# A quantized feed-forward with gate and up two steps ahead, down results in the turned rows' spare columns, and its last step finished on VectorE

**Profile.** One profiled execution on the slowest core, in us unless ns is written; L12 is line 12 of the kernel. 1 busy time (PEld: TensorE's weight loads), 2 busy tenths in 40 slices (PEclk: granted clock), 3 DMA queues, 4 the chain that ended last, 5 costly groups with the idle time before them and its releaser, 6 DMA issues.

```text
span 1264.4 us, 17047 instructions
## 1 busy us (share of the span) xinstructions
PE 1128.7 (89%) x6055; PEld 588.6 (47%) x6055; DVE 904.6 (72%) x1756; ACT 879.9 (70%) x1150; POOL 628.3 (50%) x463
## 2 busy tenths in 40 slices
PE   6999999999999999987888888799997999985765
PEld 3444444444444444432233332277775676653444
DVE  6776667766766677657888978546746786878885
ACT  2999999999989998992666767655564677733411
POOL 2877777777766777694454645014330300054232
PEclk9999999999999999996889989999998999997877
DMA  7200000000000000020000000000001000000000
GB/s 177 68 1 1 1 1 1 1 1 1 1 1 1 1 1 1 1 68 1 18 1 1 1 1 1 2 1 1 1 2 63 1 1 1 1 1 0 1 9 25
DMA packets 25695, 14.48 MB, mean 11 GB/s; under 512 B 14622, under 2 KB 24460, under 8 KB 25484
## 3 DMA queue, kind: packets, MB, share of 16 engines
q1 hardware_dynamic: 25612, 13.39, 3.8%
HBM read 12.34 MB, written 1.05 MB: 11 GB/s over the span
## 4 chain that ended last, share of the span: by engine, by line
PE 32%; POOL 31%; issue 20%; DVE 15%; ACT 1%; POOLq 0%; DMA 0%; ACTq 0%; DVEq 0%
DVE ARENA L1170 6%; POOL ARENA L2729 6%; POOL ARENA L2727 6%; POOL ARENA L2723 6%; PE PS L1041 5%; POOL WQ L2740 3%; POOL ARENA L2753 3%; PE PS L911 3%; PE PS L1425 2%; PE PS L1015 2%; PE PS L843 2%; PE PS L1449 2%; PE PS L1416 2%; PE PS L859 2%; POOL WQ L2742 2%
## 5 line engine op out<-in xcount | busy, mean ns | idle before, releaser
L2579 DVE TENSOR_SCALAR ARENA<-PS,ARENA 128x512 f32<-128x512 f32 x256 | 174.6, 745 | 55.8 <-PE PS L2216 55.2
L1170 DVE TENSOR_REDUCE ARENA<-PS 128x1 f32<-128x512 f32 x256 | 160.9, 684 | 28.1 <-PE PS L859 27.6
L1086 ACT ACTIVATE ARENA<-PS 128x1024 f32<-128x1024 f32 x128 | 128.9, 1026 | 61.8 <-PE PS L897 61.5
L2397 ACT ACTIVATE ARENA<-ARENA 128x2048 f32<-128x2048 f32 x64 | 122.2, 1912 | 59.1 <-DVE ARENA L2579 58.8
L2216 PE MATMUL PS<-ARENA 64*128 64x512 f32 x512 | 130.2, 628 | 0.0
L2404 ACT ACTIVATE ARENA<-ARENA,consts_sb 128x2048 f32<-128x2048 f32 x64 | 124.7, 1996 | 0.4
L2226 PE MATMUL PS<-ARENA 128*64 128x512 f32 x512 | 118.6, 605 | 1.3 <-issue 1.3
L2410 ACT ACTIVATE ARENA<-ARENA 128x2048 f32<-128x2048 f32 x64 | 118.5, 1900 | 0.0
L1351 POOL TENSOR_TENSOR ARENA<-ARENA 128x512 f32<-128x512 f32 x32 | 40.7, 1273 | 121.4 <-DVE ARENA L1309 120.9
L2736 POOL TENSOR_SCALAR WQ<-ARENA,consts_sb 128x512 bf16<-128x512 f32 x32 | 22.3, 696 | 153.2 <-DVE ARENA L2555 153.2
L859 PE MATMUL PS<-ARENA 32*128 32x512 bf16 x256 | 73.6, 412 | 25.2 <-DVE ARENA L1170 20.0
(11 more groups left out here) (301 smaller groups left out, 2631.7 us busy)
## 6 DMA issues: line engine op xcount, KB each, us to landing
ARENA<-in_window_bias_dram SPq DMA_DIRECT2D x1, 1536.0 KB, 6.3
WKVG<-in_L_attn_W_in_dram SPq DMA_DIRECT2D x3, 384.0 KB, 5.5
X<-in_x_dram SPq DMA_DIRECT2D x4, 256.0 KB, 3.8
W<-in_L_ffn_w_dram SPq DMA_DIRECT2D x1, 1024.0 KB
out_dram<-X SPq DMA_DIRECT2D x4, 256.0 KB, 2.3
BV<-in_L_attn_b_in_dram SPq DMA_DIRECT2D x1, 512.0 KB, 6.5
Wout<-in_L_attn_W_out_dram SPq DMA_DIRECT2D x1, 512.0 KB, 4.6
WQ<-in_L_attn_wq_dram SPq DMA_DIRECT2D x1, 512.0 KB, 3.4
```

Source lines behind the costliest of these rows:

```text
L1086: act.activation(PT[m % PT_SLOTS], bank(("cP", m)), ACT.Exp, scale=0.5).then_inc(sem("c_exp"), 1)
L1170: dve.tensor_reduce(NMX[:, w % 2, t, h:h + 1], bank(("cS", n, j)), AX.X, ALU.max, negate=True).then_inc(sem("c_max"), 1)
L2397: act.activation(chunk(u, half), chunk(u, half), ACT.Sqrt).then_inc(sem("rooted"), 1)
L2579: dve.tensor_scalar(D[:, u % 2, kt, hd, :], bank(("S", u, c)), K2[:, u % 2, kt, hd:hd + 1], 1e-30, ALU.add, ALU.max).then_inc(sem("guarded ...
```

**Old kernel.**

| | before |
|---|---|
| median of 3 runs | 1263.98 us (1263.01 to 1266.08) |
| time of the profiled execution | 1266.25 us |
| its span | 1264.4 us |
| granted TensorE clock, mean | 0.95 |
| TensorE / VectorE / ScalarE / GpSimd busy | 1128.7 / 904.6 / 879.9 / 628.3 us |
| VectorE forms hidden rows of steps 1 to 7 (L2037) at | 1195.34, 1204.29, 1216.73, 1222.53, 1232.07, 1238.36, 1246.39 us |
| 1210 to 1250 us: TensorE / VectorE / ScalarE / GpSimd busy | 26.70 / 33.30 / 7.89 / 15.31 us |
| last subtraction and multiplication by scales on GpSimd | 1252.62 to 1255.76 us |
| last turning (six transposes), last copies | 1255.81 us (1.54 us), 1257.39 us (0.59 us) and 1257.87 us (0.37 us) |

**Computes.**

```python
BLOCK = 16
_GRID = jnp.array([0.0, 0.5, 1.0, 1.5, 2.0, 3.0, 4.0, 6.0])
_MID = jnp.array([0.25, 0.75, 1.25, 1.75, 2.5, 3.5, 5.0])
def fp4_quant_dequant(x):
    xb = x.reshape(x.shape[:-1] + (x.shape[-1] // BLOCK, BLOCK))
    scale = jnp.maximum(jnp.max(jnp.abs(xb), axis=-1, keepdims=True) / 6.0, 1e-12)
    idx = jnp.searchsorted(_MID, jnp.abs(xb / scale))
    return (_GRID[idx] * jnp.sign(xb / scale) * scale).reshape(x.shape)
def fp4_linear(x, w):
    return jnp.einsum('bsk,nk->bsn', fp4_quant_dequant(x), fp4_quant_dequant(w))
gate = fp4_linear(x, w_gate)        # 128 -> 352
y = fp4_linear(x, w_up)             # 128 -> 352
h = jax.nn.silu(gate) * y
x = x + fp4_linear(h, w_down)       # 352 -> 128
```

**Change tried.** Gate, up and Silu are issued two steps ahead of the turning instead of one, and TensorE does the down product of step n-1 before them. The one ring of banks is split: two banks for the gate, four for up, two for the turned rows. The down result has no bank of its own: it is written into columns 384 to 511 of the banks of the turned rows of its own step, which are given out again only when VectorE has added it. VectorE adds the result of step n-2 in the middle of the rounding of step n, behind the product with the reciprocal scales, instead of ahead of the rounding. In the last step VectorE, not GpSimd, subtracts the constant and multiplies by the scales, one tile of 352 columns at a time; turning, copies, down product and the addition are also done tile by tile.

```diff
@@ -493,25 +493,29 @@
 def gate_and_up_jobs(n):
-    return [(("fG", n), 2, [("f_silu", n + 1)]), (("fU", n), 2, [("f_h", n + 1)])]
+    return [(("fG", n), 2, [("f_silu", n + 1)], "fG"), (("fU", n), 2, [("f_h", n + 1)], "fU")]
 def stage_f_jobs():
-    jobs = []
-    steps = B * QT // 2
-    for n in range(steps):
-        if n == 4:
-            jobs += [(("fX", B - 1), 1, [("f_x", B)])]
-        if n + 1 < steps:
-            jobs += gate_and_up_jobs(n + 1)
-        if n:
-            jobs += [(("fD", n - 1), 1, [("x_final", n)])]
-        jobs += [(("fT", n), 2, [("f_ht", n + 1)])]
-    return jobs + [(("fD", steps - 1), 1, [("x_final", steps)])]
-POOLS = {"all": range(BANKS), "D": range(0, 6), "DO": range(6, 8), "DT": range(0, 4), "E3": range(4, 7), "E7": range(0, 7), "O": range(7, 8), "E4": range(2, 6), "E2": range(6, 8), "A": range(0, 6), "PV": range(6, 7), "out0": range(7, 8), "cS": range(0, 3), "cV4": range(3, 4), "cP": range(4, 8)}
+    jobs = gate_and_up_jobs(1)
+    last = B * QT // 2 - 1
+    for n in range(last + 1):
+        if n == QUANTIZED_AT:
+            jobs += [(("fX", B - 1), 1, [("f_x", B)], "fG")]
+        if n + 2 <= last:
+            jobs += gate_and_up_jobs(n + 2)
+        if n < last:
+            jobs += [(("fT", n), 2, [("f_ht", n + 1), ("x_final", n + 1)], "fT")]
+        else:
+            jobs += [(("fL", j), 1, [("f_ht", last + 1 + j)], "fG") for j in range(2)]
+    return jobs
+QUANTIZED_AT = 4
+POOLS = {"fG": range(2, 4), "fU": range(4, 8), "fT": range(0, 2), "all": range(BANKS), "D": range(0, 6), "DO": range(6, 8), "DT": range(0, 4), "E3": range(4, 7), "E7": range(0, 7), "O": range(7, 8), "E4": range(2, 6), "E2": range(6, 8), "A": range(0, 6), "PV": range(6, 7), "out0": range(7, 8), "cS": range(0, 3), "cV4": range(3, 4), "cP": range(4, 8)}
 def place_jobs(jobs):
...
@@ -1921,7 +1925,7 @@
                     add_bias(B - 2)
                 if n == ETAIL["queries3"]:
                     add_bias(B - 1)
-            for n in range(STEPSF):
+            for n in range(STEPSF - 1):
                 scratch = X_SCRATCH[n % 2]
                 pool.wait_ge(sem("f_added"), n + 1)
...
@@ -1935,7 +1939,7 @@
                                    ).then_inc(sem("f_hq"), 1)
-        def quantize(dve, link, scratch, rows, src, n, dst, name, last=0):
+        def quantize(dve, link, scratch, rows, src, n, dst, name, last=0, between=None):
...
@@ -1953,6 +1957,8 @@
             link(dve.reciprocal(rc, sc))
             link(dve.scalar_tensor_tensor(out=by(scratch[1]), in0=v, scalar=1.0 - 2.0 ** -24, in1=wide(rc),
                                           op0=ALU.mult, op1=ALU.mult))
+            if between:
+                between()
             link(dve.tensor_scalar(M.bitcast(U32), A.bitcast(U32), 0x7F800000, None, ALU.bitwise_and))
             link(dve.tensor_scalar(M, M, 1.0, 3.0 * 2.0 ** 21, ALU.max, ALU.mult))
             added = dve.tensor_tensor(T, A, M, ALU.add)
...
@@ -1975,34 +1981,50 @@
                     mm = pe.matmul(o[:, j, 0:FI], XQT[:, b, (t + j) * P:(t + j + 1) * P], WGU[:, i, :], start=True, stop=True)
                 done(mm, (key, n))
+        def sum_of(n, j):
+            return (bank(("fT", n))[:, j] if n < STEPSF - 1 else bank(("fL", j)))[:, 3 * P:4 * P]
         def tensor_f(pe, begin, done):
-            def down(n):
-                pe.wait_ge(sem("f_ht"), n + 1)
-                o = begin(("fD", n))
-                for j in range(2):
+            last = STEPSF - 1
+            def down(n, halves=(0, 1)):
+                for j in halves:
+                    pe.wait_ge(sem("f_ht"), n + 1 + (j if n == last else 0))
                     for c, (r0, k) in enumerate(FCH):
-                        mm = pe.matmul(o[:, j * P:(j + 1) * P], HQT[0:k, n % 2, j, c * P:(c + 1) * P], WD[0:k, c, :],
+                        mm = pe.matmul(sum_of(n, j), HQT[0:k, n % 2, j, c * P:(c + 1) * P], WD[0:k, c, :],
                                        start=c == 0, stop=c == 2)
-                done(mm, ("fD", n))
+                    if n == last or j == 1:
+                        mm.then_inc(sem("f_d"), 1)
+            def turn_half(o, n, j):
+                for c, (r0, k) in enumerate(FCH):
+                    mm = pe.transpose(o[0:k, c * P:(c + 1) * P], HQ[:, n % 2, j, r0:r0 + k], ident)
+                return mm
+            gate_and_up(pe, begin, done, 1)
             for n in range(STEPSF):
-                if n == 4:
+                if n == QUANTIZED_AT:
                     pe.wait_ge(sem("f_yq"), B)
                     o = begin(("fX", B - 1))
                     for t in range(QT):
                         mm = pe.transpose(o[:, t * P:(t + 1) * P], YQ[:, (B - 1) % 2, t, :], ident)
                     done(mm, ("fX", B - 1))
-                if n + 1 < STEPSF:
-                    gate_and_up(pe, begin, done, n + 1)
                 if n:
                     down(n - 1)
-                pe.wait_ge(sem("f_hq"), n + 1)
-                o = begin(("fT", n))
-                for j in range(2):
-                    for c, (r0, k) in enumerate(FCH):
-                        mm = pe.transpose(o[0:k, j, c * P:(c + 1) * P], HQ[:, n % 2, j, r0:r0 + k], ident)
-                done(mm, ("fT", n))
-            down(STEPSF - 1)
+                if n + 2 < STEPSF:
+                    gate_and_up(pe, begin, done, n + 2)
+                if n < last:
+                    pe.wait_ge(sem("f_hq"), n + 1)
+                    o = begin(("fT", n))
+                    for j in range(2):
+                        mm = turn_half(o[:, j, :], n, j)
+                    done(mm, ("fT", n))
+                else:
+                    for j in range(2):
+                        pe.wait_ge(sem("f_hq"), n + 1 + j)
+                        done(turn_half(begin(("fL", j)), n, j), ("fL", j))
+            for j in range(2):
+                down(last, (j,))
         def silu(act, n):
             full(act, ("fG", n))
@@ -2011,22 +2033,30 @@
             act.activation(SG[:, n % 2], bank(("fG", n))[:, :, 0:FI], ACT.Silu).then_inc(sem("f_silu"), 1)
         def scalar_f(act, rstd):
+            last = STEPSF - 1
             def turned(n):
                 full(act, ("fT", n))
                 if n >= 2:
-                    full(act, ("fD", n - 2))
+                    act.wait_ge(sem("f_d"), n - 1)
                 act.copy(HQT[:, n % 2, :, 0:2 * P], bank(("fT", n))[:, :, 0:2 * P])
                 act.copy(HQT[0:96, n % 2, :, 2 * P:3 * P], bank(("fT", n))[0:96, :, 2 * P:3 * P]).then_inc(sem("f_ht"), 1)
-            for n in range(STEPSF):
-                if n == 4:
+            silu(act, 1)
+            for n in range(last):
+                if n == QUANTIZED_AT:
                     quantized_out(act, B - 1)
-                if n + 1 < STEPSF:
-                    silu(act, n + 1)
+                if n + 2 < STEPSF:
+                    silu(act, n + 2)
                 if n == 0:
                     act.preload_act_table_set("natural_log_exp_and_others")
                     rstd(5, B - 1)
                 turned(n)
+            act.wait_ge(sem("f_d"), last - 1)
+            for j in range(2):
+                full(act, ("fL", j))
+                act.copy(HQT[:, last % 2, j, 0:2 * P], bank(("fL", j))[:, 0:2 * P])
+                act.copy(HQT[0:96, last % 2, j, 2 * P:3 * P], bank(("fL", j))[0:96, 2 * P:3 * P]).then_inc(sem("f_ht"), 1)
         def hidden(dve, link, n, add):
...
@@ -2035,29 +2065,44 @@
             if n:
                 dve.wait_ge(sem("f_added"), n)
             dve.tensor_tensor(HF, SG[:, n % 2], bank(("fU", n))[:, :, 0:FI], ALU.mult).then_inc(sem("f_h"), 1)
-            if n >= 2:
-                add(n - 2)
             dve.wait_ge(sem("f_h"), n + 1)
             quantize(dve, link, X_SCRATCH[n % 2], P, HF.rearrange("p t n -> p (t n)"), 2 * FI, None, "f_added",
-                     max(n - 1, 0))
+                     max(n - 1, 0), add if n >= 2 else None)
         def vector_f(dve, link, normalize):
+            last = STEPSF - 1
             def add(n):
                 b, t = divmod(2 * n, QT)
-                full(dve, ("fD", n))
-                dve.tensor_tensor(X[:, b, t:t + 2], X[:, b, t:t + 2], bank(("fD", n))[:, 0:2 * P].rearrange("p (t d) -> p t d", t=2),
-                                  ALU.add).then_inc(sem("x_final"), 1)
-            for n in range(STEPSF):
-                if n:
-                    hidden(dve, link, n, add)
+                dve.wait_ge(sem("f_d"), n + 1)
+                dve.tensor_tensor(X[:, b, t:t + 2], X[:, b, t:t + 2], bank(("fT", n))[:, :, 3 * P:4 * P], ALU.add).then_inc(sem("x_final"), 1)
+            for n in range(1, STEPSF):
+                hidden(dve, link, n, lambda: add(n - 2))
                 if n == 1:
                     normalize(5, B - 1)
                 if n == 2:
                     quantize_y(dve, link, B - 1, n)
-            add(STEPSF - 2)
-            add(STEPSF - 1)
+            scratch = X_SCRATCH[last % 2]
```

(20 more changed lines are left out.)

**Forecast.** VectorE was taken to set the pace from 1195 to 1229 us. Steps gain about 2.0 us (5.2 of waits, 3.2 back) and the tail 2.8, together 4.8: 1259.2 us, 8 times in 10 between 1256.6 and 1262.4.

**Effect.** Run time stayed within half a per cent, down by 0.26%.

| | before | changed |
|---|---|---|
| median of 10 runs | 1264.72 us (1262.92 to 1266.48) | 1261.79 us (1259.42 to 1264.33) |
| profiled span | 1264.4 us | 1258.7 us |
| first hidden rows of the feed-forward to the end | 76.35 us | 72.58 us |
| of it: up to the hidden rows of step 4 | 34.48 us | 35.18 us |
| of it: steps 4 to 7, to the end of VectorE's last rounding addition | 30.01 us | 28.01 us |

The ratio of the times is 0.9974, with a 95% interval of 0.9965 to 0.9982: about 3.3 us faster; the medians differ by 2.9 us. The profiled spans differ by 5.7 us, but 1.9 us of that lie ahead of the feed-forward, where nothing was changed (first hidden rows at 1188.05 us before, at 1186.12 us after). In these two traces the feed-forward itself gave 3.8 us.

What follows compares the result with a forecast made beforehand.

Steps and rivals of the forecast that it cites:

- Waits of 5.2 us go away: Steps 5 and 7: VectorE's waits for the up product (2.97, 1.47 us) and down result (0.39 us, about as much) vanish.
- 3.2 us of it come back: Steps 4 to 7: small operation L1952 waits for GpSimd, 0.9 us more in steps 5 and 7, plus about 0.35 each step.
- The 0.35 us: Steps 4 to 7: with the addition behind it, L1952 comes 0.4 us earlier and waits about 0.35 us longer in each.
- The later addition: VectorE's addition of the down result: moving it later helps remove 5.2 us of waits, but lengthens L1952 about 0.35 us a step.
- The tail, 2.8 us: Tail: 2.8 us off, VectorE's 0.9 and 0.5 us replacing GpSimd's 3.1, some tile overlap, TensorE about 0.7 us late.
- The way to a slower kernel: Steps 4 to 7: TensorE's loop takes 9 us or more at half clock against VectorE's 7; about 1267 us; slower by over 0.3%: 0.06.

**Why the prediction came out mostly right, and which terms were off.**

**The main cause.** The change gained because VectorE no longer waits for TensorE in the last four steps of the feed-forward, and because the tail got shorter; half of these waits came back as contention between VectorE and GpSimd. Of 5.2 us of waits 2.6 us came back as a small VectorE operation that waits for GpSimd (5.2 us instead of 2.5 us in the four steps), and 0.5 us by the addition's place in mid-step. Steps 4 to 7 went from 30.0 to 28.0 us and the tail from 11.9 to 9.4 us, while 0.7 us were lost ahead of them. (The tail is what follows VectorE's last rounding addition.) That is 3.8 us in the profile, and the time went from 1264.72 to 1261.79 us (ratio 0.9974, interval 0.9965 to 0.9982). Forecast were 1259.2 us, from 1263.98 us before, with 4.8 us gained, and a range of 1256.6 to 1262.4; a gain of over 0.3% was held likeliest, and 0.26% was measured.

**Waits of 5.2 us go away: right.** The prediction took the waits of VectorE in steps 5 and 7 off. It had waited 2.97 and 1.47 us for the up product and 0.4 us twice for the down result. In the changed kernel it runs through steps 4 to 7 without a wait. With gate and up put back to one step ahead, and the rest kept, it waited 14.9 us for the up product in these steps and the kernel took 1270.49 us.

**3.2 us of it come back: right in sum, and the contention is now shown.** The prediction let a small VectorE operation stand still beside GpSimd's multiplication, 0.9 us in steps 5 and 7, and 0.35 us longer in each of four steps, since the addition no longer came before it. Each of the steps 4 to 7 takes 7.04 us, of which the small operation on 44 scales takes 1.3 us; alone it takes 0.19 us, the rest is waiting for GpSimd's multiplication. With GpSimd's subtraction cut to 16 of 704 columns, so that the multiplication was over in time, the operation took 0.19 us and the four steps 24.1 instead of 28.0 us; the kernel took 1256.02 us, with a wrong output. In the traces that is 3.7 us of the feed-forward (72.58 less 68.93), about as much as the whole change gave. The 0.35 us were over-sized as contention: with the addition first the operation took 1.08 us in steps 5 and 6, so its later place lengthens it by 0.21 us. The addition itself costs 0.12 us more in the middle of the rounding: there the next operation starts 0.33 us later for it (1.26 us after the product's start instead of 0.93), ahead of the rounding 0.21 us (1.13 us instead of 0.92). Together that is again 0.33 us a step.

**The later addition: right as a cost in the steps, no gain elsewhere.** The prediction counted it among what removes waits, at a cost of 1.4 us in steps 4 to 7. Put back ahead of the rounding, it gave 1.3 us in these steps and, with a tail shorter by 0.5 us and 0.2 us in the steps before, 2.0 us in the feed-forward; that kernel took 1258.19 us. What the later addition avoids is little: with it put back VectorE waited for a down result once, 0.34 us.

**The tail, 2.8 us: nearly right in sum, by luck, and wrong in its reason.** The prediction counted VectorE's faster subtraction and multiplication as a main part of the gain, and let TensorE come 0.7 us after the rows are ready. But the last turning started no earlier: 3.27 us after the rounding in the kernel before (1255.81 less 1252.54), 3.40 us in the changed one. TensorE came 1.9 us after the first half was ready and 1.4 us after the second: the turning of step 6 had to wait for the addition in mid-step 7, and its copies and a down product of 2.93 us followed. With the last step given back to GpSimd, by tile, the last turning started at the same 3.4 us after the rounding.

What shortened the tail, then, lies behind that start: going tile by tile (1.4 us, from 11.96 us for the whole last step on GpSimd to 10.59 us by tile, some 0.3 us of it clock) and a granted TensorE clock of 0.94 instead of 0.59 from the last turning on (1.2 us). The tiles are shown by the traces; the medians of these two kernels, 1263.12 and 1262.62 us, do not tell them apart. Where the clock's part comes from is not settled: two traces of the by-tile kernel on GpSimd have the lower clock (0.59 and 0.58), the one trace of the changed kernel the higher (0.94). Their executions as timed take about the same at an equal mean clock (1262.38 to 1262.84 and 1262.21 to 1262.63 us at 0.951), which speaks for a difference between executions and against a gain from VectorE. So the sum came near 2.8 us because the clock gave what VectorE's finishing did not. Without the 1.2 us the feed-forward would have gained 2.6 us, near the 2.9 us between the medians; this is a sum and not a measurement.

**Nothing was counted ahead of step 4: the missing term.** These steps got 0.7 us longer. The prediction said nothing of them. With the addition back ahead of the rounding they were still 0.46 us longer than before, 0.34 us of it a wait of VectorE in step 1: in the new split of the banks the up product waits for an addition that is still reading one of them. The other 0.24 us are the later addition in steps 2 and 3. With 0.7 us here and 0.3 us less in the tail, the forecast gain of 4.8 us becomes the 3.8 us of the traces.

**The way to a slower kernel was not taken.** The prediction named a loop of turning, copies, down product, gate and up that would take 9 us or more at the half clock. Its price was right: in step 2, at a granted clock of 0.54, it took 9.5 us (1206.83 to 1216.29 us), while VectorE had other work. But it never held VectorE up in steps 4 to 7. The granted clock was 0.68 in step 4, 1.00 in steps 5 and 6 and 0.53 in step 7, so the half clock never lasted for several steps of this loop. With the lead cut to one step TensorE did set the pace, with steps 4 to 6 of 8.9 to 11.5 us.

**What to carry to other kernels.**

When a wait is taken away from an engine, look at what its instructions will then stand beside: here a wait of 3 us had kept a small VectorE operation clear of GpSimd, and without it the operation took 1.3 instead of 0.19 us in each step. Sharing a PSUM bank between two results ties its release to the last reader of both, so an addition moved to a later place delays the next turning and, at the end of the kernel, everything behind it. Before work is moved to a faster engine, check that its consumer is free by then; TensorE was not, and what the traces show to have paid is the finer tiles. And look at how far the profiled executions lie from their medians: here the two traces made 3.8 us of a change that gave 2.9 us.

**What the runs showed of the hardware that was not expected.**

TensorE's granted clock made about as much of the tail (1.2 us) as the tiles did (1.4 us). With the same start of the last turning, 3.4 us after the rounding, turning, copies, down product and additions took 3.3 us at a mean of 0.95 (1252.71 to 1255.99 us; 0.94 up to the start of the last addition) and 4.5 us at 0.59 (1253.81 to 1258.29 us). When the turning started 1.6 us earlier, with the addition ahead of the rounding, the clock was still at 0.50, and most of the earlier start was lost: the tail got only 0.46 us shorter. The Trainium skill says on the page "TensorE: Matmul & The Clock Gate", section "Part 1: The HAM clock gate (the "warmup" mystery)", that the clock has two levels, 1.2 and 2.4 GHz; the traces agree, with 0.50 or 1.00 in short stretches and values between only where it changes.

The meeting of VectorE and GpSimd is not confined to the small operation on 44 scales. This is the changed kernel, where VectorE rounds the inputs of the last batch while GpSimd finishes step 2:

```profile
1209.23 1.15 DVE L1956 TENSOR_SCALAR ARENA<-ARENA 128x32 f32<-128x32 f32 x1
...
1210.81 1.55 DVE L1958 SCALAR_TENSOR_TENSOR ARENA<-Y,ARENA 128x512 f32<-128x512 f32 x1
```

An operation with two inputs in SBUF, 0.69 us when alone (before, at 1184.34 us), took 1.55 us beside GpSimd's multiplication (1210.43 to 1211.81 us) and ended 0.55 us behind it. The small operation ahead of it took 1.15 us and ended at 1210.38 us, 0.03 us behind GpSimd's subtraction. The kernel before has the same two, with 1.16 and 1.55 us (at 1210.59 and 1212.16 us), so the change neither brought nor removed this. Not only the small operation pays when the two engines meet.
